# Pairwise products of features: order of the first loads, and where the matmuls on zeros stand

## The diff under test

The four repeated loads of single rows of `x` become two of two rows each, both issued by ScalarE's queue. `x` by rows moves from SyncE's queue to ScalarE's, ahead of `w`. The first chunk of `x` of the head moves from ScalarE's queue to SyncE's, right behind `v`, and `x` of the groups goes ahead of the second chunk. Of five matmuls on zeros ahead of the turning of `v` four are left, and two more stand behind it.

```diff
--- before.py
+++ after.py
@@ -64,7 +64,7 @@
     PLACES = UNITS * TILES + 1
     MADE = HEADS * FOUR
     MOVED = HALVED + HEADS * HEAD_EACH
-    WARMING = 5
+    WARMING = (4, 2)
 
     linear_out = out[:, 0:F]
     inter_out = out[:, F:F + F * F]
@@ -128,11 +128,12 @@
 
             return o + 1 if n == 0 and o < 2 else HALVED + n * HEAD_EACH + o // 2 + 1
 
-        def load_pair(engine, k, j):
+        def load_pair(engine, k):
 
             rows = (H if k == 0 else 1) * PAD
-            engine.dma_start(x_pair[j * rows:(j + 1) * rows, k, :],
-                             x[2 * k + j:2 * k + j + 1, :].to_broadcast([rows, F])).then_inc(x_pair_loaded[k], DMA)
+            engine.dma_start(x_pair[0:2 * rows, k, :],
+                             x[2 * k:2 * k + 2, :].rearrange("j (a f) -> j a f", a=1).to_broadcast([2, rows, F])
+                             ).then_inc(x_pair_loaded[k], DMA)
 
         def pair_at(i, place):
 
@@ -200,13 +201,11 @@
         @block.sync
         def _(sp):
             sp.dma_start(v_sb[:, :, :], v.rearrange("(h p) k -> p h k", p=P)).then_inc(v_loaded, DMA)
-            load_pair(sp, 0, 1)
-            load_pair(sp, 1, 1)
-            sp.dma_start(x_head[:, 1, :], x[CHUNK:HEAD_BATCHES, :]).then_inc(x_head_loaded, DMA)
-            sp.dma_start(x_rows[:, :, :], x.rearrange("(p c) f -> p c f", c=ROWS)).then_inc(x_rows_loaded, DMA)
+            sp.dma_start(x_head[:, 0, :], x[0:CHUNK, :]).then_inc(x_first_loaded, DMA)
 
             sp.dma_start(x_sets[:, :].rearrange("p (n f) -> p n f", f=F),
                          x[HEAD_BATCHES:B, :].rearrange("(n p) f -> p n f", p=CHUNK)).then_inc(x_sets_loaded, DMA)
+            sp.dma_start(x_head[:, 1, :], x[CHUNK:HEAD_BATCHES, :]).then_inc(x_head_loaded, DMA)
 
             def store_head(n, e0, e1, done):
                 rows = inter_out[n * FOUR + e0:n * FOUR + e1, :]
@@ -420,16 +419,20 @@
                 make_step(i, 3, 1, 0)
                 make_step(i, 3, 1, 1)
 
+            def work_on_zeros(n):
+
+                for _ in range(n):
+                    pe.matmul(FIRST_WHOLE[1][:, 0, 0:P], zeros[:, :], zeros[:, :], start=True, stop=True)
 
             pe.wait_ge(idle_zeroed, 1)
-            for n in range(WARMING):
-                pe.matmul(FIRST_WHOLE[1][:, 0, 0:P], zeros[:, :], zeros[:, :], start=True, stop=True)
+            work_on_zeros(WARMING[0])
             pe.wait_ge(ident_ready, 1)
             pe.wait_ge(v_repeated, 1)
             for h in range(H):
                 tr = pe.transpose(HEAD_TURNED[:, 0, h * P:(h + 1) * P],
                                   head_v[:, h, :, :].rearrange("p e k -> p (e k)"), ident[:, :])
             tr.then_inc(head_turned, 1)
+            work_on_zeros(WARMING[1])
             pe.wait_ge(head_pick_ready, 1)
             pe.wait_ge(x_first_loaded, DMA)
             spread_head(1, FIRST_SPREAD[:, 0, :])
@@ -465,9 +468,9 @@
 
         @block.scalar
         def _(act):
-            load_pair(act, 0, 0)
-            load_pair(act, 1, 0)
-            act.dma_start(x_head[:, 0, :], x[0:CHUNK, :]).then_inc(x_first_loaded, DMA)
+            load_pair(act, 0)
+            load_pair(act, 1)
+            act.dma_start(x_rows[:, :, :], x.rearrange("(p c) f -> p c f", c=ROWS)).then_inc(x_rows_loaded, DMA)
             act.dma_start(w_rows[:, :], w.rearrange("(a f) -> a f", a=1).to_broadcast([P, F])).then_inc(w_loaded, DMA)
 
             for j in range(2):
@@ -518,7 +521,7 @@
                             .to_broadcast([P, H, FOUR, K])).then_inc(v_repeated, 1)
             dve.wait_ge(head_turned, 1)
             for k in range(PAIRS):
-                dve.wait_ge(x_pair_loaded[k], 2 * DMA)
+                dve.wait_ge(x_pair_loaded[k], DMA)
                 rows = slice(0, P if k == 0 else 2 * PAD)
                 dve.tensor_tensor(pair_sides[rows, k, :], HEAD_TURNED[rows, 0, :], x_pair[rows, k, :],
                                   ALU.mult).then_inc(pair_sides_ready, 1)
```

## What the kernel has to compute

```python
def reference(x, w, v):          # x 512x256, w 256, v 256x16, all f32
    linear = w * x
    vv = v @ v.T
    inter = jnp.einsum('bi,bj,ij->bij', x, x, vv)
    return jnp.concatenate([linear, inter.reshape(B, -1)], axis=1)   # 512 x (256 + 65536)
```

## Baseline

| | |
|---|---|
| time, median of 3 runs | 340.17 us (339.98 to 340.54) |
| the profiled execution | 337.61 us, span 335.9 us |
| busy | PE 83%, PEld 48%, DVE 54%, ACT 58%, POOL 3% |
| DMA | 136.36 MB, mean 406 GB/s |
| HBM | read 1.39 MB, written 134.74 MB |
| output stores of 1024 KB | 126, median 25.2 us from issue to landing |
| load of `x_rows` (512 KB) | 6.9 us from issue to landing |
| load of `x_sets` (448 KB) | 8.2 us |
| loads of `x_pair` (32 or 64 KB) | 2.4 to 2.6 us |

### One profiled run, no edit

How to read it: one execution, slowest core, us unless ns; L and a number is a source line. 1 busy time by engine, 2 the same in 40 slices (tenths; PEclk the granted TensorE clock), 3 DMA queues, 4 the chain that set the end, 5 groups by cost and what they waited for, 6 DMA issues and landing times.

```text
span 335.9 us, 3523 instructions
## 1 busy us (share of the span) xinstructions
PE 278.9 (83%) x1260; PEld 160.8 (48%) x1260; DVE 182.3 (54%) x196; ACT 193.9 (58%) x485; POOL 11.0 (3%) x21
## 2 busy tenths in 40 slices
PE   7998999999998999898989798879889699970000
PEld 7766546565654455454545455445535335540000
DVE  6989566666665455565644565645646446641000
ACT  3666577777765566575755576655747447752000
POOL 5700000000000000000000000000000000000000
PEclk9999999999998799799899799999979969996555
DMA  5999999999999999999999999999999999999997
GB/s 138 377 407 397 394 380 416 421 416 420 422 420 413 421 421 421 421 417 421 421 421 415 420 421 418 421 420 421 422 420 416 420 423 421 417 421 421 422 422 296
DMA packets 26561, 136.36 MB, mean 406 GB/s; under 512 B 2544, under 2 KB 3888, under 8 KB 12208
## 3 DMA queue, kind: packets, MB, share of 16 engines
q1 hardware_dynamic: 26224, 135.88, 99.2%
q10 hardware_dynamic: 320, 0.26, 0.4%
HBM read 1.39 MB, written 134.74 MB: 405 GB/s over the span
## 4 chain that ended last, share of the span: by engine, by line
DMA 55%; PE 25%; ACT 6%; SPq 1%; DVE 1%; issue 1%; ACTq 0%
DMA out_dram<-inter 54%; PE banks L383 16%; ACT inter L504 6%; PE banks L369 5%; PE banks L376 2%; SPq L245 1%; PE banks L308 1%; DMA x_head<-in_r_x_dram 1%; DVE inter L554 0%; PE banks L453 0%; DVE inter L568 0%; ACTq L134 0%; PE banks L325 0%; PE banks L346 0%; ACT inter L482 0%
## 5 line engine op out<-in xcount | busy, mean ns | idle before, releaser
L504 ACT ACTIVATE inter<-banks,scales 128x256 f32<-128x256 f32 x448 | 173.7, 479 | 97.1 <-PE banks L383 61.5
L383 PE MATMUL banks<-moving,fixed 64*128 64x512 f32 x896 | 219.7, 627 | 3.0 <-ACT inter L504 2.0
L568 DVE TENSOR_TENSOR inter<-banks,scales 128x1024 f32<-128x1024 f32 x112 | 135.6, 1223 | 110.9 <-PE banks L383 69.6
L383 PEld LDWEIGHTS banks<-moving,fixed 64*128 64x128 f32 x896 | 129.7, 196 | 92.2 <-issue 50.6
L376 PE MATMUL banks<-x_sets,pick 32*128 32x512 f32 x54 | 31.9, 671 | 18.4 <-DVE inter L568 18.4
L376 PEld LDWEIGHTS banks<-x_sets,pick 32*128 32x128 f32 x54 | 8.1, 187 | 39.9 <-DVE inter L568 39.9
L369 PE MATMUL banks<-sides 32*128 32x256 f32 x240 | 21.6, 401 | 0.5 <-DVE sides L546 0.5
L528 DVE TENSOR_TENSOR moving<-banks,vT 128x512 f32<-128x512 f32 x28 | 19.3, 690 | 4.2 <-PE banks L376 2.3
L482 ACT ACTIVATE inter<-banks 128x512 f32<-128x512 f32 x30 | 16.3, 595 | 8.5 <-PE banks L369 8.5
L554 DVE COPY inter<-banks 128x512 f32<-128x512 f32 x30 | 19.2, 680 | 2.8 <-PE banks L369 2.8
L369 PEld LDWEIGHTS banks<-sides 32*128 32x128 f32 x240 | 15.8, 191 | 4.9 <-DVE sides L546 3.0
(11 more groups left out here) (38 smaller groups left out, 19.8 us busy)
## 6 DMA issues: line engine op xcount, KB each, us to landing
out_dram<-inter SPq DMA_DIRECT2D x126, 1024.0 KB, 25.2
out_dram<-inter SPq DMA_DIRECT2D x4, 256.0 KB, 5.3
out_dram<-inter SPq DMA_DIRECT2D x2, 512.0 KB, 7.4
x_rows<-in_r_x_dram SPq DMA_DIRECT2D x1, 512.0 KB, 6.9
out_dram<-linear SPq DMA_DIRECT2D x1, 512.0 KB, 11.4
x_sets<-in_r_x_dram SPq DMA_DIRECT2D x1, 448.0 KB, 8.2
w_rows<-in_L_rec_w_dram ACTq DMA_DIRECT2D x1, 128.0 KB, 5.4
x_pair<-in_r_x_dram ACTq DMA_DIRECT2D x1, 64.0 KB, 2.5
```

The lines of the kernel that those rows point to most:

```text
L383: mm = pe.matmul(pair_at(i, place_of(u, h))[:, n, :, :].rearrange("p s f -> p (s f)"), fixed[rows, PAIR * u + n, :, :].rearrange("p q c -> ...
L504: move = act.activation(inter[:, m % SLOTS, s, 1, t * F:(t + 1) * F], pair_at(m % ROUND, place_of(u, 1))[:, n, s, :], ACT.Copy, scale=scal ...
L568: dve.tensor_tensor(inter[:, m % SLOTS, :, 0, t * F:(t + PAIR) * F] .rearrange("p s (t f) -> p t s f", t=PAIR), pair_at(m % ROUND, place_o ...
```

## Timing with the edit

With the change the kernel takes 344.51 us (344.23 to 344.99) against 340.28 us; 4.2 us slower.

A forecast was written before the change was run, and what follows sets the result against it. The prediction took DMA transfers to bound the kernel from about 7 us on. Filling the early hole (0.65 us) and earlier first products (at most 0.05 us) summed to -0.7 us, giving 339.5 us, range 338.8 to 340.4.

The forecast's parts named there:

- the stream of transfers: From about 7 us on transfers set the pace, so a shift of when they become full should reach the end nearly whole.
- the sign of the shift: Start of the kernel: transfers were to become full earlier, for a sum of -0.7 us.
- The failed step: Kernel start: small loads the first products need are issued before the large ones, held against the case that they land late.
- 0.4 to 0.6 us for each issue: Load queues at the start: each small load issued ahead of the large ones costs its queue some 0.4 to 0.6 us.
- 2.0 was forecast: Issue of the two large loads, at 3.03 and 3.50 us before: expected at about 2.0 and 1.8 us.
- The term of -0.65 us for filling the hole: Between 4 and 7 us: earlier large loads fill most of 0.88 us of unused transfer time, 0.65 us counted.
- The rival that was named: Kernel start: early large loads share engines with small ones, which land 1.5 us later; stores begin late, 341.0 us; slower given 0.10.
- The 0.3 us on the turning of `v`: Turning of `v`, starting at 3.21 us: one matmul on zeros fewer gives back about 0.3 us; at most 0.05 us added.

## Afterwards

### Why the prediction was wrong

**The main cause: the last of the small loads that the first products need lands late, and the stream of stores starts 4.9 us later.** The two repeated loads of two rows are each carried by two of the 16 DMA engines, and the early large loads hold them up further. The second of them lands at 10.6 us instead of 4.5, the first store goes out at 12.26 us instead of 7.37 (against a profile of the kernel before at 340.24 us), and the span is 4.8 us longer. With the merge alone, put into the kernel before, the kernel took 343.38 us against 340.37: 3.0 us more, where the whole change costs 4.2. With the merge undone in the change, the four loads on both queues again, it took 342.38 us, 2.1 us less than the change.

What the forecast said of the stream of transfers held: a shift at its start reaches the end nearly whole. By the times of their DMA packets the change has moved its first 4 MB 4.7 us later than the kernel before (22.0 against 17.3 us), and it is 4.7 us behind at the end as well. The forecast had the sign of the shift wrong.

**The failed step.** The forecast gave the merged loads no cost in its sum. It held that the early large loads could do little harm because all small loads that the first products need are issued ahead of them. It looked at the order of issue and took the landing for granted: the small loads before took 2.4 to 2.6 us. The merged ones land 5.9 us (issue at 0.81) and 8.6 us (issue at 1.99) after theirs. With the large loads held back until the merged ones had landed, the DMA share was 0.11 to 0.14, that of two engines of 16, and the second merged load was complete at 7.7 us, still 3.2 us late. The Trainium skill has this in "DMA: Bandwidth & Descriptors", in the section "Why a DMA increments its semaphore by 16 and not by 1": the number of engines is the largest one up to 16 that divides the slowest dimension of both access patterns. The traces agree: the two loads, of two rows on the side of `x` and 128 and 64 partitions on the other, leave 60 small packets fewer (2484 under 512 B, before 2544), which is 4 x 16 less 2 x 2.

The order of issue did not hold either. The forecast counted 0.4 to 0.6 us for each issue; the first merged load took ScalarE's queue 1.15 us. So the second went out at 1.99 us, behind the first large load at 1.82, and the other large load at 2.56 us, where 2.0 was forecast.

**The term of -0.65 us for filling the hole.** The large loads did fill the hole of the transfers between 4 and 7 us, and no gain showed. What counted is when the stream of stores takes over. With the merge undone and the large loads still early, the loads were done by 9 us, the first store went out at 9.55, and the share between 9 and 10 us was 0.00; the time was 342.38 us against 340.17, 2.2 us more, and the first store was 2.2 us later. In that kernel the first rows of `x` were issued 0.54 us behind the first large load and landed at 7.2 us, where they land at 4.6 us with the large loads last. Of these 2.6 us, 0.5 are a later issue (2.57 instead of 2.04 us); the load itself took 4.6 us instead of 2.6. In the change itself the early large loads made the second merged load land at 10.6 us instead of 7.7; with them held back the kernel took 341.93 us, 2.6 us less, though the same bytes went out 5 to 6 us later. About 1.2 us of that came from stores that ran faster between 20 and 50 us, for a reason that was not found.

**The two causes do not add up, because the first store waits for the landing that comes last.** The merge alone costs 3.0 us, the early large loads without it 2.2, both together 4.2. The table has the landing of the last small load that the first products need, the first store, the end of TensorE's low speed at the start (spreading matmuls of 0.63 us, then 0.37) and the time:

| kernel | last small load lands, us | first store, us | TensorE slow until, us | time, us |
|---|---|---|---|---|
| before (profile at 340.24 us) | 4.6 (`x_head`) | 7.37 | 15.4 | 340.37 |
| change, merge undone, loads on both queues | 7.2 (`x_head`) | 9.55 | 18.0 (quick from 4.3 to 7.7) | 342.38 |
| change, large loads held back | 7.7 (`x_pair`) | 10.39 | 14.2 | 341.93 |
| change, four loads on one queue | 8.0 (`x_pair`) | 9.66 | 28.3 | 342.30 |
| before with the merge alone | 8.8 (`x_pair`) | 10.79 | 23.8 | 343.38 |
| change, TensorE kept at work | 10.6 (`x_pair`) | 12.21 | 4.9 | 342.71 |
| change | 10.6 (`x_pair`) | 12.26 | 20.5 | 344.51 |

The landing is not all. In four of these kernels the time rises over that of before nearly as the first store does (by 4.2 us for 4.9, 3.0 for 3.4, 2.2 for 2.2 and 1.9 for 2.3). The other two end 1.5 and 2.5 us earlier than their first store alone would give: the one with the large loads held back, whose stores ran at up to 407 GB/s, and the one with TensorE kept at work.

**The rival that was named** (small loads 1.5 us late, 341.0 us) had the right side and half of the mechanism, contention, but not the merged pattern. The last repeated load was 6.1 us late, and the time 3.5 us above the rival's.

**The 0.3 us on the turning of `v`**, of which the sum took at most 0.05. It started at 3.02 us instead of 3.21, as forecast in kind; in the change it lay on no path, because the products waited for the late loads.

**TensorE's speed**, which had no term in the forecast, has a share. In the change its spreading matmuls take 0.63 us until 20 us; with 16 more matmuls on zeros, ahead of the products and between the first two pairs, they take 0.37 us at once, and the kernel took 342.71 us, 1.8 us less. But the kernel before has a slow stretch as well in its execution of 340.24 us, to 15.7 us, so the low speed is not what sets the two apart. The profiled executions with it took 340.24 us before and 344.99 with the change, 4.8 us apart; those without it took 337.61 us before and 342.75 in the change with TensorE kept at work, 5.1 apart. The second difference is an estimate only, for the stores' rates of that pair differ too (407 and 374 GB/s between 18 and 24 us).

**Left open.** A kernel with the small loads unmerged and all of them ahead of the large ones, but these earlier than before, was not tried. Nor was the work on zeros in the kernel before.

### What to carry to other kernels

Merging two loads is meant to save an issue of about half a microsecond. Here the larger merged load saved none (1.15 us of its queue, two of a single row about as much) and the smaller one 0.6 us. Look at the first dimension of the new pattern: two rows there meant two engines of 16, and 5.9 us to landing instead of 2.5. Fewer small packets, and a DMA share of about an eighth while nothing else is under way, give it away in the profile. At a kernel's start, look for the small load that lands last before the first product, and issue the large ones behind it: filling idle transfers early gained nothing here, for it moved the hole behind the loads.

### What the runs showed of the hardware

- A merged load held up what followed on its queue: with the merge alone in the kernel before, a 32 KB load behind it had its first piece in at 3.5 us and its last at 8.0.
- The issue of a merged load can take ScalarE's queue longer: the one of 128 KB took 1.15 us and the one of 64 KB 0.54, where one of a single row took 0.55 to 0.6 us.
- The rate of the stores in the head differs from run to run, 374 to 407 GB/s between 18 and 30 us in stretches whose DMA share is 1.02 to 1.05; why was not found.
